# Ten products of the identity by itself in TensorE's queue after each burst of Gelu

### Which function is being tuned?

```python
for i in range(DEPTH):                                   # 4
    h = _ln(x, attn_ln_g[i], attn_ln_b[i])
    q, k, v = jnp.split(h @ Wqkv[i], 3, axis=-1)         # 4 heads of 64
    a = jax.nn.softmax(jnp.einsum('bhqd,bhkd->bhqk', q, k) * scale, axis=-1)
    o = jnp.einsum('bhqk,bhkd->bhqd', a, v)
    x = x + o.transpose(0, 2, 1, 3).reshape(Bsz, -1, HEADS * DH) @ Wo[i] + bo[i]
    h = _ln(x, ff_ln_g[i], ff_ln_b[i])
    x = x + jax.nn.gelu(h @ W1[i] + b1[i], approximate=False) @ W2[i] + b2[i]
```

### What does the change do?

In the items of `round_of(k, 7)`, that is k = 7, 11, ..., 31, ten products of the 128x128 identity by its own first 112 columns are put between the keys and the transposes. They write 112 columns of PSUM that nothing reads.

```diff
                 for hd in range(HEADS):
                     pe.matmul(ps_u[:, hd // 2, hd % 2 * CC:(hd % 2 + 1) * CC], mu_all[:, l, hd * 128:hd * 128 + 128],
                               hp[:, c * CP:(c + 1) * CP, 0:TOK], start=True, stop=True)
+                if round_of(k, 7) is not None:
+                    for _ in range(10):
+                        pe.matmul(ps[:, 1, 400:512], ident, ident[:, 0:112], start=True, stop=True)
                 for i in range(2):
                     m = c * CP + 4 * i
                     mm = pe.transpose(ps_t[:, i, :], hp[:, m:m + 4, :].rearrange("p a k -> p (a k)"), ident)
```

### What did one profiled run look like?

How to read it: one execution, slowest core, us unless ns; L and a number is a source line. 1 busy time by engine, 2 the same in 40 slices (tenths; PEclk the granted TensorE clock), 3 DMA queues, 4 the chain that set the end, 5 groups by cost and what they waited for, 6 DMA issues and landing times.

```text
span 387.4 us, 11735 instructions
## 1 busy us (share of the span) xinstructions
PE 308.9 (80%) x5118; PEld 257.0 (66%) x5118; DVE 213.0 (55%) x514; ACT 234.4 (61%) x449; POOL 61.6 (16%) x108
## 2 busy tenths in 40 slices
PE   4999899995787877887787877878767788568894
PEld 4999889984666656676675766757653667445662
DVE  3847966774656447356465564655541357634505
ACT  3359899895344745656566565575755355327665
POOL 4010000000122222212222122221220202220000
PEclk9999999998599899889899898998986569959996
DMA  8999998600000000000000000000000000000001
GB/s 320 430 424 430 426 371 325 241 2 0 0 3 3 2 3 3 2 2 3 1 3 2 2 2 3 3 3 2 2 0 2 2 2 3 3 2 2 2 3 58
DMA packets 4546, 29.89 MB, mean 77 GB/s; under 512 B 784, under 2 KB 1808, under 8 KB 2320
## 3 DMA queue, kind: packets, MB, share of 16 engines
q1 hardware_dynamic: 4496, 29.14, 18.6%
HBM read 28.57 MB, written 0.56 MB: 75 GB/s over the span
## 4 chain that ended last, share of the span: by engine, by line
PE 45%; DVE 23%; ACT 19%; issue 5%; POOL 5%; DMA 2%; SPq 0%; DVEq 0%; POOLq 0%
PE ps L910 6%; ACT sqp L646 6%; PE ps L935 4%; DVE pt L1157 3%; PE ps L927 3%; ACT arena L735 3%; PE ps L364 3%; POOL pn L1220 3%; PE ps L975 3%; PE ps L990 2%; DVE sqp L1046 2%; PE ps L449 2%; PE ps L784 2%; DMA hp<-in_pk 2%; DVE sm L1150 2%
## 5 line engine op out<-in xcount | busy, mean ns | idle before, releaser
L646 ACT ACTIVATE sqp<-arena 128x3072 f32<-128x3072 f32 x16 | 44.2, 2759 | 14.5 <-DMA arena<-in_x 14.3
L910 PE MATMUL ps<-hp,mu_all 128*128 128x136 f32 x256 | 46.6, 334 | 6.8 <-DVE hp L1144 6.8
L784 PE MATMUL ps<-arena,wp 128*64 128x128 f32 x768 | 48.0, 283 | 1.1 <-DMA arena<-in_x 1.1
L910 PEld LDWEIGHTS ps<-hp,mu_all 128*128 128x128 f32 x256 | 39.3, 226 | 12.2 <-DVE hp L1144 7.6
L784 PEld LDWEIGHTS ps<-arena,wp 128*64 128x64 f32 x768 | 43.9, 142 | 2.4 <-DVE wp L1037 1.2
L735 ACT ACTIVATE arena<-ps 128x544 f32<-128x544 f32 x32 | 20.5, 642 | 39.0 <-PE ps L975 39.0
L1046 DVE TENSOR_TENSOR sqp<-sqp 128x1536 f32<-128x1536 f32 x16 | 28.1, 1756 | 16.3 <-ACT sqp L646 16.3
L1157 DVE STREAM_TRANSPOSE pt<-pn 128x512 f32<-128x512 f32 x32 | 22.8, 711 | 24.5 <-POOL pn L1220 24.5
L935 PE MATMUL ps<-arena,vo_all 128*128 128x136 f32 x256 | 36.2, 286 | 0.0
L935 PEld LDWEIGHTS ps<-arena,vo_all 128*128 128x128 f32 x256 | 34.1, 197 | 1.0
L715 ACT ACTIVATE arena<-ps 128x544 f32<-128x544 f32 x32 | 20.0, 624 | 22.9 <-PE ps L914 22.7
(11 more groups left out here) (183 smaller groups left out, 622.2 us busy)
## 6 DMA issues: line engine op xcount, KB each, us to landing
arena<-in_x SPq DMA_DIRECT2D x16, 1536.0 KB, 11.0
pt<-in_pk SPq DMA_DIRECT2D x1, 1280.0 KB, 15.1
pk<-in_pk SPq DMA_DIRECT2D x1, 642.0 KB, 8.3
pk<-in_pk SPq DMA_DIRECT2D x1, 606.0 KB, 7.6
out<-arena SPq DMA_DIRECT2D x8, 68.0 KB, 1.7
hp<-in_pk SPq DMA_DIRECT2D x1, 408.0 KB, 3.2
hp<-in_pk SPq DMA_DIRECT2D x1, 384.0 KB, 8.1
wimg<-x SPq DMA_DIRECT2D x2, 4.2 KB, 2.0
```

Source lines behind the costliest of these rows:

```text
L646: act.activation(sqp[:, q % 2, :], xin[:, q % RING, :, :].rearrange("p k n -> p (k n)"), ACT.Square).then_inc(s["squares"], 1)
L784: mm = pe.matmul(ps_patch(c)[64 * f:64 * f + 64, :], wp[:, HALF * h2 + j, :], xin[:, q % RING, j, f * PC:(f + 1) * PC], start=(h2 == 0 and ...
L910: pe.matmul(ps_u[:, hd // 2, hd % 2 * CC:(hd % 2 + 1) * CC], mu_all[:, l, hd * 128:hd * 128 + 128], hp[:, c * CP:(c + 1) * CP, 0:TOK], sta ...
```

### What were the times without the change?

| | before |
|---|---|
| time, median of 2 runs | 390.3 us (388.82 to 391.78) |
| the profiled execution | 389.08 us, span 387.4 us |
| PE busy | 308.9 us (80%) |
| PEld / ACT / DVE / POOL busy | 257.0 / 234.4 / 213.0 / 61.6 us |
| mean granted TensorE clock | 0.895 of full speed |
| chain that ended last, by engine | PE 45%, DVE 23%, ACT 19% |
| L910 (keys), products | 46.6 us, 256 instructions |

### Faster or slower?

Slower: a run takes 1.9% more time than it did.

| | before | with the ten products |
|---|---|---|
| time, median | 390.12 us (10 runs, 386.51 to 397.94) | 399.74 us (11 runs, 394.19 to 407.34) |
| the profiled execution | 389.08 us, span 387.4 us | 395.23 us, span 393.5 us |
| PE busy | 308.9 us | 311.5 us |
| mean granted TensorE clock | 0.895 | 0.936 |
| L910 (keys), products | 46.6 us | 42.5 us |

The ratio is 1.0193, 95% interval 1.0124 to 1.0263. It is lower than the ratio of the two medians, because disturbed executions are left out of it; the executions of this kernel spread more than those of the kernel before, and the profiled one is among its quicker ones. The kernel is slower, and whether by more than 2% the interval leaves open. PE's busy time rose by only 2.6 us, although the products alone add some 15.5, since the other instructions ran at the slow clock less often (the keys alone took 4.1 us less).

The account below looks back on a forecast made before the run. The prediction took TensorE's own queue to bound the kernel where the change acts: 390.3 us before, plus 14.3 for the products, minus 5.5 for spared slow spells, gives 399 us, range 391 to 406.

Parts of the forecast that it names:

- the likeliest side: Whole kernel: slower by over 2%, chance 0.55, against 0.42 for within 2% and 0.03 for faster by over 2%.
- TensorE's queue sets the end at the burst: Third burst, keys to feed-forward output: gapless on TensorE; ScalarE's copy has 1.7 us to spare, the outputs behind the transposes none.
- The price of the products: Between keys and transposes: twenty instructions of 0.095 to 0.11 us, about 2.05 us in each of seven items, 14.3 us on the path.
- What the clock gives back: Slow spells some 8 us after the burst: fuller PE ahead of the thin stretch spares some, 5.5 us of some 12.
- The step on which spells go: Behind each burst: of seven spells at about 1.8 us each, a bit under half go; the thin stretch stays.
- The other side: Whole kernel, not slower: every spell goes, 12 us come back, time ends at 392 us; no chance of its own given.

### Why was the prediction right?

The forecast was 399 us in a range of 391 to 406, slower by a little over 2% as the likeliest side. Measured were 399.74 us against 390.12, with a ratio of 1.0193 (1.0124 to 1.0263). Time and direction fit; on which side of 2% the change lies, the interval leaves open.

**The main cause.** The ten products stand on the path and take 2.22 us of it in each of seven items, about 15.5 us at the full clock; slow spells of TensorE (stretches at a granted clock of 0.50, 1.2 instead of 2.4 GHz) that no longer come give some 6 to 8 us of it back. With all thin stretches of PE filled with further products, and the clock at 1.00 over the rounds read, adding the ten moved the median from 378.28 to 393.41 us and a round from 22.45 to 24.66, which is their bare price. A round is the time from one burst to the next, a burst the hidden products and two Gelus that come once in four items. With the change alone, six rounds went from 145.85 to 152.81 us. Six rounds of 22.45 us without a spell are 134.7; the kernel before so lost 11.15 us in them to the slow clock, in seven spells, and the one after, with 13.3 us of products, loses 4.8, in three. Either way a spell costs 1.6 us. The sum is 13.3 - 6.35 = 6.95 us.

**That TensorE's queue sets the end at the burst, with no slack behind the transposes: right.** The chain holds the products with their full 2.22 us, and the feed-forward output behind them still releases VectorE at once. That ScalarE could take up its copy of the keys 1.7 us late helped nothing, as forecast.

**The price of the products: right, a little low.** They were put at 2.05 us per item, 14.3 in all; they measured 2.22, 15.5 in all. An instruction of 112 columns took 0.111 us, the same as a transpose of 128 columns (0.11), so the shorter moving operand saved nothing. In three of seven items they ran partly at the slow clock and took 2.58 to 3.04 us.

**What the clock gives back: near in size, wrong in how.** The forecast was 5.5 us, from a bit under half of the spells that follow the burst. Measured were 6.35 us in six rounds of one execution (9.4 over its whole span, which grew by 6.1, with 3.1 of them behind the last burst), 5.9 by the medians of all executions (390.12 + 15.5 - 399.74) and 8.0 by the ratio (15.5 - 7.5, with 5.3 to 10.7 from its interval). The step on which spells go was wrong. The forecast had a spell in every round some 8 us behind the burst, at 1.8 us each; the kernel before had it in five of the six rounds with keys there, at 1.6 us each. All of them went with the ten products (keys 1.20 us in every round), not under half. In their place the spell at the burst itself, with hidden products and keys, came at four of seven bursts (before at two). The forecast tied the spells to thin stretches of PE, but counted on them one by one; they trade places. With nine products in idle places behind the burst, no spell was left there, but every burst had one in its hidden products or keys, and the time was 387.72 us against 389.56. Only with the idle places ahead of the burst filled too did all go, for 378.28 us.

So that the time came out within 1 us of the forecast is in part luck: the price was put 1.2 us too low and the gain 0.4 to 2.5 us too low, and the gain was argued from a share of spells that was not the one measured. The other side, that every spell goes and the time ends at 392 us, can be read too: with every spell of the rounds gone the kernel with the ten products took 393.41 us, but the ten did not bring that about alone.

**That activity pays it back and not the shift in time: shown for the spell behind the burst.** A pause of the same length (transposes 3.12 us after the keys instead of 3.25) took 413.18 us, with two slow spells in most rounds. The nine products in idle places shifted nothing, and the spell behind the burst was gone.

The Trainium skill, "TensorE: Matmul & The Clock Gate", section "Part 1: The HAM clock gate (the "warmup" mystery)", says that the throttled state is the default and that activity releases the throttle. The runs agree: the granted clock was 0.92 over the rounds before (131.5 to 283 us), 0.96 with the ten (131.5 to 290 us) and 1.00 over 134 to 230 us with all thin stretches filled. The same section says that the clock's decisions are not tied to a kernel's start, so that one kernel differs from run to run. The executions with the ten products spread from 394.19 us (mean clock 0.932) to 407.34 (0.905), which is in line with it; that the phase is the reason was not tried by itself.

### What carries over to other kernels?

Work added to keep TensorE's clock up must stand where TensorE is idle. The same product between keys and transposes cost its 0.22 us each time it ran, and 18 of them a round in waits left a spell-free round at 22.45 us and gained 2.9%. Count the slow spells of a whole round before and after, because a spell driven out of one thin stretch can come back at the next, and leave the time as it was. Judge such fillers by whether the granted clock over the whole round reaches 1.00, not by one stretch that got faster.

### What did the runs show of the hardware that was not expected?

- A pause of TensorE of some 2 us brought a slow spell right behind it in six of seven items: the eight instructions of the feed-forward output took 1.99 to 2.08 us instead of 1.14, and most rounds 27.3 us instead of 24.0.
- The placement matters more than the amount. Over the rounds TensorE was busy 126.44 of 158.5 us with the ten products and its clock was 0.96; with nine in its waits it was busy 130.57 of 151.5 us, against 118.61 without, and the clock was 0.92 in both.
- With twenty products in one place the spells behind the burst, gone with ten, were back in four of the six rounds that have keys there.
- With the nine products in waits the hidden products of the seven bursts took 1.19, 1.26, 1.43, 1.60, 1.78, 1.96 and 2.15 us, at rounds of 24.08 us: the fall of the clock came a little earlier against the round each time. So where a spell falls was not set by the round's own thin stretches alone; what else sets it was not tried.
- A float32 product of a 128x128 operand by 112 columns takes two instructions of 0.111 us each, back to back.
